# An attention layer on one core: TensorE's side job put ahead of the value products in every step

## The chip, the cores and the metric

The kernel runs on 1 core of one Trainium2 chip. The metric is the device time of one execution in microseconds (us), lower is better. A time without a unit below is in microseconds.

## The reference, cut to what matters

The input is x of 32 sequences of 256 rows of 128 numbers. There are 16 heads of 8 numbers each.

```
xn = layernorm(x)
q = rope(xn @ Wq.T + bq);  k = rope(xn @ Wk.T + bk);  v = xn @ Wv.T + bv
attn = softmax(einsum('bhqd,bhkd->bhqk', q, k) / sqrt(8))
vals = einsum('bhqk,bhkd->bhqd', attn, v)
ffn  = (fp8(xn) @ fp8(weight).T) * scales + bias          # fp8 values, f32 sums
out  = x + vals @ Wo.T + bo + ffn
```

## The kernel before

Every engine has its own program, written out by hand, and the engines meet at semaphores; nothing reorders the work. One sequence is a batch. After a lead-in that normalises and turns x, the 32 batches run one after the other, four to a round of the loop (`UNROLL = 4`, `rounds`), and each batch is cut into eight steps, s = 0 to 7, of two heads each. TensorE does three things in a step, in the order that `pe_batch` gives:

- **S, the scores** (`scores`): for the two heads of step s it computes the scores with keys on partitions into `ps_cols` (L1012), whose exponentials ScalarE takes, and in between the scores with queries on partitions into `ps_rows` (L989) for a later batch, five steps ahead (`LEAD = 5`), of which VectorE takes only the row maxima (L859). Each head has its own half of `ps_cols`, so a head's scores wait for the exponential of the head two before (`probs_ready`, in `await_cols`); a `ps_rows` bank waits for the row maxima of two steps before (`rows_reduced`). The 16 exponentials of a batch (ScalarE, L623) come two to a step.
- **V, the values** (`sum_values`, L1043): probabilities times v for heads whose exponentials are two steps old. The last V of a batch comes in step 1 of the next batch. Then ScalarE copies the sums to `valuesT` (L666), after the two exponentials of step 1; the first V of the next batch, in step 2, waits for that copy (`values_copied`).
- **D, the side job** (`side_job`): everything else that needs TensorE, one job to a step, by two tables, one for even and one for odd batches. The number tells which batch the job belongs to, counted from the present one:

```
EVEN = {1: ("turn_heads", -2), 2: ("out", -2), 3: ("k0", 4), 4: ("turn_maxima", 1), 5: ("turn_values", -1),
        6: ("k1", 4)}
ODD = {0: ("v0", 1), 1: ("turn_heads", -2), 2: ("out", -2), 3: ("v1", 1), 4: ("turn_maxima", 1),
       5: ("turn_values", -1), 6: ("q0", 5), 7: ("q1", 5)}
```

All side jobs write the same PSUM bank, `ps_side`. So every side job first waits until the one before has been read out of it, and then for its own input:

```
                if due(count := side(name, it, j) - 1):
                    pe.wait_ge(side_read, count)
```

ScalarE reads out q, k (L637), v (L657), turn_maxima (L642) and turn_heads (to `headsT`, L647), each after the two exponentials of its step, and turn_heads also after the copy to `valuesT`. VectorE reads out turn_values (L869 the reciprocal, L875 the product `heads`) and out (L894 `ffn`, L895 `attn`), each after the row maxima of its step. GpSimd, the DMA queues and the rest of VectorE's work stand outside the step's order.

Three lines of code carry the links that matter here: L1080 is turn_values, L1097 turn_heads, L1103 and L1106 are out; L1062 is q and k, L1068 is v, L1073 turn_maxima. Out needs `headsT` of the turn_heads one step before it; the job in step 6 needs the bank free of the turn_values in step 5.

Below, S6, V6 and D6 stand for the scores, the values and the side job of step 6, and so on. An "odd" or "even" batch is one that goes by the table ODD or EVEN.

Of the kernel before, what the change touches and what calls it, by code (L numbers as in the profile page):

```python
# [80 lines left out]
def attention_and_ffn(nc, tables, x, wq, bq, wk, bk, wv, bv, wo, bo, wf, bf, out):  # L81
# [5 lines left out]
    def exists(it, k):  # L87
        return not isinstance(it, int) or 0 <= UNROLL * it + k < BATCH

    def batch(it, k):  # L90
        return it * UNROLL + k
# [12 lines left out]
    def group_at(groups, it, k, s):  # L104

        return groups.get((UNROLL * it + k, s)) if lead_in(it) else None

    def side(name, it, k):

        if isinstance(it, int):  # L110
            return side_at.get((name, UNROLL * it + k), -1) + 1
        first = side_at[name, UNROLL + k]
        for r in range(1, ROUNDS - 2):
            assert side_at[name, UNROLL * r + k] == first + per_round * (r - 1)
        return it * per_round + (first - per_round + 1)

    def due(count):

        return not isinstance(count, int) or count > 0
# [15 lines left out]
    with ExitStack() as ctx:  # L135
# [803 lines left out]
        def _(pe):  # L939
            mm = nc.tensor.matmul  # L940
            def turn_group(group):
                r = group % 2
                pe.wait_ge(normalised, group + 1)
                pe.wait_ge(pool_normalised, group + 1)
                pe.wait_ge(act_normalised, group + 1)

                if due(count := group - 1):
                    pe.wait_ge(group_copied, count)
                for i in range(GROUP):
                    ins = nc.tensor.transpose(turned_rows(r, i // 4)[:, i % 4 * P:(i % 4 + 1) * P], xn[:, r, i, :],  # L950
                                              ident)
                ins.then_inc(group_turned, 1)
# [12 lines left out]
            def await_rows(it, k, s):  # L965

                ka, u = k + 1 + (s + LEAD) // 8, (s + LEAD) % 8
                if not exists(it, ka):
                    return
                done = batch(it, ka) * 8 + u  # L970
                if u == 0:
                    pe.wait_ge(stack_loaded[ka % UNROLL], (it + ka // 4 + 1) * 32)
                if isinstance(it, int) and batch(it, ka) == 0 and u == 1:

                    pe.wait_ge(group_copied, GROUPS - 1)

                if due(count := done - 1):
                    pe.wait_ge(rows_reduced, count)

            def score_rows(it, k, s, j, half):  # L980


                ka, u = k + 1 + (s + LEAD) // 8, (s + LEAD) % 8
                if not exists(it, ka):
                    return
                t, buf = u // 2, ka % UNROLL
                head = 2 * (u % 2) + j
                rows = slice(32 * head, 32 * head + 32)
                ins = mm(ps_rows[u % 2][:, j, half, :], q_stack[rows, buf, t, half * P:(half + 1) * P],  # L989
                         k_stack[rows, buf, t, :], start=True, stop=True)  # L990
                if j == 1 and half == 1:
                    ins.then_inc(rows_scored, 1)

            def await_cols(it, k, s, j):

                if not exists(it, k):
                    return
                if s % 2 == 0 and j == 0:
                    pe.wait_ge(shift_loaded[s // 2][k % 2], (it * 2 + k // 2 + 1) * 16)

                if due(count := batch(it, k) * HEADS + 2 * s + j - 1):
                    pe.wait_ge(probs_ready, count)

            def score_cols(it, k, s, j, kt):


                if not exists(it, k):
                    return
                buf, t = k % UNROLL, s // 2
                head = 2 * (s % 2) + j  # L1010
                rows = slice(32 * head, 32 * head + 32)
                ins = mm(ps_cols[:, j, kt * SEQ:(kt + 1) * SEQ], k_stack[rows, buf, t, kt * P:(kt + 1) * P],  # L1012
                         q_stack[rows, buf, t, :], start=True, stop=True)
                if kt == 1:
                    ins.then_inc(cols_scored, 1)

            def scores(it, k, s):


                await_rows(it, k, s)  # L1020
                for j in range(2):
                    await_cols(it, k, s, j)
                    for half in range(2):
                        score_cols(it, k, s, j, half)
                        score_rows(it, k, s, j, half)

            def sum_values(it, k, s):

                k, s = (k, s - 2) if s >= 2 else (k - 1, s + 6)
                if not exists(it, k):  # L1030
                    return
                buf, t, kt = k % UNROLL, s // 2, s % 2
                g, e = t // 2, t % 2
                if kt == 0:
                    pe.wait_ge(probs_ready, batch(it, k) * HEADS + 4 * t + 4)
                if s == 0:

                    if due(count := batch(it, k)):
                        pe.wait_ge(values_copied, count)
                    pe.wait_ge(side_read, side("v1", it, k - k % 2))  # L1040
                for j in range(4):
                    h = 4 * t + j
                    ins = mm(ps_values[32 * j:32 * j + 32, g * SEQ:(g + 1) * SEQ], v_pad[:, buf, kt, h, :],  # L1043
                             probs[:, h % 8, kt * SEQ:(kt + 1) * SEQ],
                             start=(e == 0 and kt == 0), stop=(e == 1 and kt == 1))
                if kt == 1:
                    ins.then_inc(values_summed, 1)
# [62 lines left out]
            def pe_batch(it, k):  # L1110
                for s in range(8):
                    scores(it, k, s)
                    sum_values(it, k, s)
                    side_job(it, k, s)
                    if group := group_at(TURN_GROUPS, it, k, s):
                        turn_group(group)

            def body(it):
                for k in range(UNROLL):
                    pe_batch(it, k)  # L1120

            rounds(pe, body)
            pe_batch(ROUNDS, 0)
            pe_batch(ROUNDS, 1)


# [39 lines left out]
```

## Time and profile before

| | before |
|---|---|
| median of 3 runs | 495.67 us (494.51 to 502.52) |
| the profiled execution, its own time | 497.53 us |
| its span, first to last instruction | 495.5 us |
| mean granted TensorE clock | 0.935 |
| TensorE (PE) busy | 426.6 us, 86% |
| VectorE (DVE) busy | 417.2 us, 84% |
| ScalarE (ACT) busy | 367.7 us, 74% |
| GpSimd (POOL) busy | 308.5 us, 62% |

The span is the time from the first to the last instruction that the hardware profiler saw. The profiled execution is one of its own, 1.86 us above the median of the others. "PEld" is TensorE's weight load, which runs beside its matmuls. Three engines are busy for most of the span, so a busy share alone does not tell which of them holds the others up.

### The profile page before, as it was taken

To read this page: it belongs to the slowest core of one execution; us is meant where nothing else is said; L and a number is where in the kernel's file an instruction comes from. 1 tells how busy PE (TensorE), PEld (TensorE's weight loads), DVE (VectorE), ACT (ScalarE), POOL (GpSimd) and SP (SyncE) were. 2 spreads that over 40 slices of the span, in tenths; PEclk is the share of its full clock that TensorE was granted. 3 is DMA by queue.
4 is the path that set the end of the run, shared out by engine and by line. 5 is a ranking of instruction groups with operands and counts; after the bars stand their busy time and mean duration, and the time that the engine had idled before them with its cause. 6 is when DMAs were issued, how large, how long until landed. Compare 5 with 4: busy or idle time off the path is not lost.

```text
span 495.5 us, 15342 instructions
## 1 busy us (share of the span) xinstructions
PE 426.6 (86%) x5004; PEld 177.7 (36%) x5004; DVE 417.2 (84%) x689; ACT 367.7 (74%) x814; POOL 308.5 (62%) x386
## 2 busy tenths in 40 slices
PE   0453889999999999999999999999999999989994
PEld 0333332334343434343333333333434343434332
DVE  4999797888889888988898988998898989889611
ACT  2555427878888878888888878888787888878881
POOL 4375473677776766677667666766776777722233
PEclk9865556999999999999999999999999999999997
DMA  8435024142414241515142332424142424130010
GB/s 239 132 105 171 2 86 119 65 131 69 131 61 142 70 146 54 159 54 156 57 135 78 116 97 90 123 75 131 62 137 75 139 77 139 56 110 23 25 44 21
DMA packets 82539, 48.34 MB, mean 98 GB/s; under 512 B 4163, under 2 KB 80326, under 8 KB 82502
## 3 DMA queue, kind: packets, MB, share of 16 engines
q1 hardware_dynamic: 74182, 43.67, 28.9%
q10 hardware_dynamic: 8320, 4.19, 3.0%
q8 instruction: 21, 0.34, 0.3%
q14 instruction: 16, 0.13, 0.1%
HBM read 26.09 MB, written 17.30 MB: 88 GB/s over the span
## 4 chain that ended last, share of the span: by engine, by line
PE 48%; DVE 13%; issue 12%; ACT 11%; DMA 5%; POOL 5%; SPq 3%; ACTq 1%; DVEq 0%; POOLq 0%
PE ps_values L1043 15%; PE ps_cols L1012 13%; ACT probs L623 9%; PE ps_side L1062 6%; PE ps_side L1068 4%; PE ps_side L1103 3%; DMA k_stack<-scratch_k 3%; PE ps_side L1080 3%; DMA xg<-in_L_attn_x 2%; DVE maxima L859 2%; DVE stats L710 2%; DVE heads L875 2%; PE ps_side L1097 1%; DVE inverse L869 1%; DVE largest L763 1%
## 5 line engine op out<-in xcount | busy, mean ns | idle before, releaser
L859 DVE TENSOR_REDUCE maxima<-ps_rows 128x4 f16<-128x1024 f32 x256 | 311.7, 1227 | 33.6 <-PE ps_rows L989 30.4
L623 ACT ACTIVATE probs<-ps_cols 128x512 f32<-128x512 f32 x512 | 278.4, 600 | 51.2 <-PE ps_cols L1012 49.3
L1043 PE MATMUL ps_values<-probs,v_pad 128*32 128x256 f32 x2048 | 164.7, 393 | 4.5 <-ACT valuesT L666 1.3
L1012 PE MATMUL ps_cols<-q_stack,k_stack 32*128 32x256 f16 x1024 | 138.8, 275 | 16.9 <-ACT probs L623 6.8
L989 PE MATMUL ps_rows<-k_stack,q_stack 32*128 32x256 f16 x1024 | 138.7, 282 | 2.9 <-ACT xnT L594 2.0
L507 POOL TENSOR_SCALAR x_magic<-x_magic 128x256 f32<-128x256 f32 x32 | 13.0, 407 | 110.8 <-DVE x_magic L909 70.0
L1012 PEld LDWEIGHTS ps_cols<-q_stack,k_stack 32*128 32x128 f16 x1024 | 42.6, 92 | 108.0 <-ACT probs L623 64.6
L1043 PEld LDWEIGHTS ps_values<-probs,v_pad 128*32 128x32 f32 x2048 | 41.3, 108 | 60.7 <-issue 60.0
L470 POOL TENSOR_TENSOR turned<-turned,table 128x512 f32<-128x512 f32 x32 | 40.7, 1273 | 9.1 <-ACT turned L637 8.9
L637 ACT ACTIVATE turned<-ps_side,bias_cols 128x256 f32<-128x256 f32 x64 | 30.4, 474 | 20.7 <-PE ps_side L1062 19.6
L989 PEld LDWEIGHTS ps_rows<-k_stack,q_stack 32*128 32x128 f16 x1024 | 41.5, 93 | 8.8 <-issue 3.4
L476 POOL TENSOR_TENSOR rotated<-turned 128x512 f32<-128x512 f32 x32 | 40.8, 1276 | 2.5
L473 POOL TENSOR_TENSOR turned<-turned,table 128x512 f32<-128x512 f32 x32 | 40.9, 1278 | 0.0
L485 POOL TENSOR_TENSOR parts<-rotated,parts 128x512 f16<-128x512 f32 x32 | 37.1, 1158 | 2.7
L526 POOL TENSOR_TENSOR result<-attn,ffn 128x256 f32<-128x256 f32 x32 | 21.5, 671 | 19.0 <-DVE attn L895 19.0
L894 DVE SCALAR_TENSOR_TENSOR ffn<-ps_side,small,bf_rows 128x256 bf16<-128x256 f32 x32 | 15.5, 484 | 20.7 <-PE ps_side L1106 20.3
L1062 PE MATMUL ps_side<-xc,wqT 128*64 128x256 f32 x128 | 23.7, 452 | 4.6 <-DMA xc<-xnT 2.1
L657 ACT COPY v_pad<-ps_side 128x128 f32<-128x128 f32 x64 | 13.9, 269 | 16.9 <-PE ps_side L1068 16.9
L513 POOL TENSOR_TENSOR x_sum<-x_clipped,x_magic 128x256 f32<-128x256 f32 x32 | 23.2, 726 | 4.7 <-POOL x_clipped L509 0.2
L1062 PE MATMUL ps_side<-xc,wkT 128*64 128x256 f32 x128 | 22.3, 428 | 3.9 <-ACT turned L637 2.0
L447 POOL TENSOR_SCALAR xn<-xg,minus_mean,rstd 128x128 f32<-128x128 f32 x24 | 11.1, 474 | 22.5 <-DVE rstd L748 22.5
L1068 PE MATMUL ps_side<-wvT,xc 128*128 128x128 f32 x128 | 23.8, 311 | 1.4 <-DVE small L881 1.3
(99 smaller groups left out, 461.9 us busy)
## 6 DMA issues: line engine op xcount, KB each, us to landing
q_stack<-scratch_q SPq DMA_DIRECT2D x32, 256.0 KB, 3.5
k_stack<-scratch_k SPq DMA_DIRECT2D x32, 256.0 KB, 3.8
xg<-in_L_attn_x ACTq DMA_DIRECT2D x8, 512.0 KB, 5.4
xc<-xnT SPq DMA_DIRECT2D x16, 256.0 KB, 2.4
scratch_q<-parts SPq DMA_DIRECT2D x16, 256.0 KB, 2.5
scratch_k<-parts SPq DMA_DIRECT2D x16, 256.0 KB, 2.5
x_rows<-in_L_attn_x SPq DMA_DIRECT2D x32, 128.0 KB, 2.1
out<-result SPq DMA_DIRECT2D x32, 128.0 KB, 2.0
```

What stands on the lines that cost most here:

```text
L470: g.tensor_tensor(turned[:, c, 1, :].rearrange("p (two w) -> p two w", two=2), q[:, ::-1], table[:, T_SIN:T_SIN + 2 * SEQ].rearrange("p (t ...
L473: g.tensor_tensor(turned[:, c, 2, :].rearrange("p (two w) -> p two w", two=2), q, cos, ALU.mult)\
L476: g.tensor_tensor(rotated[:], turned[:, c, 1, :], turned[:, c, 2, :], ALU.add).then_inc(pool_rotated, 1)
L485: g.tensor_tensor(parts[:, c, :, 1], whole, parts[:, c, :, 0], ALU.subtract).then_inc(low_cut, 1)
L623: nc.scalar.activation(probs[:, h % 8, :], ps_cols[:, h % 2, :], ACT.Exp, scale=SCALE)\
L637: ins = nc.scalar.activation(turned[:, c, 0, two * SEQ:(two + 1) * SEQ], ps_side[:, 0:SEQ], ACT.Identity, bias=bias_cols[:, two, c:c + 1])
L859: v.tensor_reduce(to, ps_rows[u % 2][:], AX.X, ALU.max, negate=True).then_inc(rows_reduced, 1)
L989: ins = mm(ps_rows[u % 2][:, j, half, :], q_stack[rows, buf, t, half * P:(half + 1) * P], k_stack[rows, buf, t, :], start=True, stop=True)
L1012: ins = mm(ps_cols[:, j, kt * SEQ:(kt + 1) * SEQ], k_stack[rows, buf, t, kt * P:(kt + 1) * P], q_stack[rows, buf, t, :], start=True, stop= ...
L1043: ins = mm(ps_values[32 * j:32 * j + 32, g * SEQ:(g + 1) * SEQ], v_pad[:, buf, kt, h, :], probs[:, h % 8, kt * SEQ:(kt + 1) * SEQ], start= ...
L1062: ins = mm(ps_side[b * P // 2:(b + 1) * P // 2, 0:SEQ], w[:, two * P // 2:(two + 1) * P // 2], xc[:, r, b * SEQ:(b + 1) * SEQ], start=True ...
L1068: ins = mm(ps_side[:, i * P:(i + 1) * P], xc[:, r, b * SEQ + i * P:b * SEQ + (i + 1) * P], wvT[:], start=True, stop=True)
```

## The change

In each step TensorE does the side job directly behind the scores, and the values last. It was scores, values, side job. Nothing is added or removed, and the programs of the other engines stay as they are.

```diff
             def pe_batch(it, k):
                 for s in range(8):
                     scores(it, k, s)
+                    side_job(it, k, s)
                     sum_values(it, k, s)
-                    side_job(it, k, s)
                     if group := group_at(TURN_GROUPS, it, k, s):
                         turn_group(group)
```

TensorE's program of steps 5 and 6 of an even batch in the loop, before. The names are output<-inputs; L1012 and L989 are the scores, of which only the last rows of a step are shown.

```order
L989 MATMUL ps_rows<-k_stack,q_stack 128x256
L1043 MATMUL ps_values<-probs,v_pad 32x256 x4
L1056 REGISTER_ALU
L1080 MATMUL ps_side<-table,valuesT 128x128 x4
...
L989 MATMUL ps_rows<-k_stack,q_stack 128x256
L1043 MATMUL ps_values<-probs,v_pad 32x256 x4
L1056 REGISTER_ALU
L1062 MATMUL ps_side<-xc,wkT 64x256 x2
```

The same steps of TensorE's program after the change.

```order
L989 MATMUL ps_rows<-k_stack,q_stack 128x256
L1056 REGISTER_ALU
L1080 MATMUL ps_side<-table,valuesT 128x128 x4
L1043 MATMUL ps_values<-probs,v_pad 32x256 x4
...
L989 MATMUL ps_rows<-k_stack,q_stack 128x256
L1056 REGISTER_ALU
L1062 MATMUL ps_side<-xc,wkT 64x256 x2
L1043 MATMUL ps_values<-probs,v_pad 32x256 x4
```

Between the two side jobs stand V6 and S6 in the old order (S6 first), and V5 and S6 in the new one (V5 first); what stood between the end of S6 and D6 now stands behind D6.

TensorE's program of steps 1 and 2 of the same loop, before: turn_heads, then out.

```order
L989 MATMUL ps_rows<-k_stack,q_stack 128x256
L1043 MATMUL ps_values<-probs,v_pad 32x256 x4
L1056 REGISTER_ALU
L1097 MATMUL ps_side<-table,heads 128x128 x2
...
L989 MATMUL ps_rows<-k_stack,q_stack 128x256
L1043 MATMUL ps_values<-probs,v_pad 32x256 x4
L1056 REGISTER_ALU
L1103 MATMUL ps_side<-woT,headsT 128x128 x2
L1106 MATMUL ps_side<-w8T,x 128x128 x2
```

And after the change.

```order
L989 MATMUL ps_rows<-k_stack,q_stack 128x256
L1056 REGISTER_ALU
L1097 MATMUL ps_side<-table,heads 128x128 x2
L1043 MATMUL ps_values<-probs,v_pad 32x256 x4
...
L989 MATMUL ps_rows<-k_stack,q_stack 128x256
L1056 REGISTER_ALU
L1103 MATMUL ps_side<-woT,headsT 128x128 x2
L1106 MATMUL ps_side<-w8T,x 128x128 x2
L1043 MATMUL ps_values<-probs,v_pad 32x256 x4
```

Out now follows S2 at once; V1, whose end lets ScalarE copy `valuesT`, has moved behind turn_heads.

## Rows read from the trace of the kernel before

**Rows 1.** The page: granted TensorE clock in 40 slices of the span, in tenths.

```profile
PEclk9865556999999999999999999999999999999997
```

**Rows 2.** Chain that ended last, steps 5 to 6: start, duration, what.

```profile
239.49 0.36 DVE inverse L869
...
239.96 0.44 DVE heads L875
```

**Rows 3.** Timeline of PE, steps 5 and 6: start, duration, line, operation, count.

```profile
238.21 0.64 PE L1043 MATMUL ps_values<-probs,v_pad 128*32 128x256 f32 x8
238.78 0.66 PE L1080 MATMUL ps_side<-table,valuesT 128*128 128x128 f32 x4
239.37 0.28 PE L1012 MATMUL ps_cols<-q_stack,k_stack 32*128 32x256 f16 x1
...
239.71 0.64 PE L1043 MATMUL ps_values<-probs,v_pad 128*32 128x256 f32 x8
240.44 0.65 PE L1062 MATMUL ps_side<-xc,wkT 128*64 128x256 f32 x4
```

**Rows 4.** Timeline of DVE, step 5.

```profile
238.35 1.23 DVE L859 TENSOR_REDUCE maxima<-ps_rows 128x4 f16<-128x1024 f32 x1 [0.41 <-PE ps_rows L989]
```

**Rows 5.** Timeline of PE, steps 1 to 3 of an odd batch, then of an even one.

```profile
244.51 0.64 PE L1043 MATMUL ps_values<-probs,v_pad 128*32 128x256 f32 x8
...
246.28 0.64 PE L1043 MATMUL ps_values<-probs,v_pad 128*32 128x256 f32 x8
246.85 0.71 PE L1103 MATMUL ps_side<-woT,headsT 128*128 128x128 f32 x4
...
247.61 0.28 PE L1012 MATMUL ps_cols<-q_stack,k_stack 32*128 32x256 f16 x1
...
257.38 0.64 PE L1043 MATMUL ps_values<-probs,v_pad 128*32 128x256 f32 x8
...
258.32 0.28 PE L1012 MATMUL ps_cols<-q_stack,k_stack 32*128 32x256 f16 x1
...
259.41 0.71 PE L1103 MATMUL ps_side<-woT,headsT 128*128 128x128 f32 x4
```

**Rows 6.** Timeline of ACT around step 1, odd batch (first row) and even batch.

```profile
245.57 0.61 ACT L666 COPY valuesT<-ps_values 128x512 f32<-128x512 f32 x1
...
258.16 0.59 ACT L666 COPY valuesT<-ps_values 128x512 f32<-128x512 f32 x1
258.64 0.38 ACT L647 COPY headsT<-ps_side 128x256 f32<-128x256 f32 x1
```

**Rows 7.** Who waited for whom: total, times, longest.

```profile
ACT turned L637 <- PE ps_side L1062: 19.6, 39, 2.4
ACT v_pad L657 <- PE ps_side L1068: 16.9, 32, 3.7
```

**Rows 8.** Timeline of ACT, steps 6 and 7.

```profile
241.14 0.47 ACT L637 ACTIVATE turned<-ps_side,bias_cols 128x256 f32<-128x256 f32 x1 [0.26 <-PE ps_side L1062]
241.51 2.15 ACT L623 ACTIVATE probs<-ps_cols 128x512 f32<-128x512 f32 x4
```

**Rows 9.** A PE wait of 1.58 us, and busy times and clock of its stretch.

```profile
441.13 0.28 PE L1012 MATMUL ps_cols<-q_stack,k_stack 32*128 32x256 f16 x1 [1.58 <-DMA k_stack<-scratch_k]
...
434.00:460.00 26.00, 23.17 (x300) 9.65 (x300) 23.20 (x30) 20.15 (x44) 7.25 (x12) 1.00 0.22 64
```

**Rows 10.** Timeline of PE at half clock: lead-in, then batch 0.

```profile
60.95 0.61 PE L989 MATMUL ps_rows<-k_stack,q_stack 32*128 32x256 f16 x4
61.59 1.22 PE L1068 MATMUL ps_side<-wvT,xc 128*128 128x128 f32 x4
...
78.40 0.39 PE L1012 MATMUL ps_cols<-q_stack,k_stack 32*128 32x256 f16 x1
...
78.95 1.08 PE L1043 MATMUL ps_values<-probs,v_pad 128*32 128x256 f32 x8
```

## The prediction

> **What bounds the kernel now.** I read the granted clock first: from the eighth slice of 40 on it is at nine tenths or more but for the last slice [rows 1], and 1.00 in a stretch late in the loop [rows 9], so the loop of 32 batches can be read at one clock. The busy shares of the table in the section on time (86, 84 and 74%) name no engine, so I went to the chain of waits, and from there to the timelines of three engines over two batches. In the chain the steps go mostly from a side job through VectorE or ScalarE back to TensorE: at step 5 it passes from turn_values to the reciprocal and to `heads` [rows 2], and D6 starts when `heads` has been written, 239.96 + 0.44 = 240.40, then 240.44 [rows 3]. So what decides in such a step is not how much TensorE has to do but what it can do while the bank `ps_side` is read out.
>
> TensorE's own pieces, start to start at full clock: V takes 0.57 (238.21 to 238.78), turn_values 0.59 (238.78 to 239.37), scores that wait for nothing 0.34 (239.37 to 239.71) [rows 3]; turn_heads 0.37 (258.32 - 257.38 - 0.57) and out 0.76 (246.85 to 247.61) [rows 5]. I take q and k at the 0.59 of turn_values, since D6 is a job of the same 4 matmul records.
>
> **The change, part by part.** It moves 0.57 us of work, V, from before each side job to behind it. TensorE has the same work between one side job and the next, so where nothing waits nothing changes: D, V, S, D, V, S takes as long as V, D, S, V, D, S. What changes is what stands between the end of a step's scores and its side job. Where the side job has to wait for something whose time hangs on the scores or the exponentials of the step before, V used to fill the wait, and now TensorE stands still with V queued behind the waiting matmul. I followed two batches, one odd and one even, step by step, with the starts of the rows and each wait put where the program has it. Two places lose.
>
> First, step 5 to 6, in every batch from 1 to 26 (turn_values starts in batch 1, and the tables have no job in step 6 after batch 26, as the batch it would serve is beyond 31). S5 ends at 238.21 in the old order [rows 3]. New: turn_values runs 238.21 to 238.80, V5 to 239.37, S6 to 239.71. The bank comes free when it did: VectorE begins the row maxima of step 5 at 238.35 [rows 4], which S5 releases and not the side job, and only then the reciprocal at 239.49 and `heads` to 240.40 [rows 2]. Turn_values, 0.57 earlier, would have been ready for it at 238.92 (in the rows the reciprocal starts 0.71 after turn_values does), which helps nothing. So D6 still starts at 240.44, where TensorE now waits 0.73 instead of 0.16. D6 takes 0.59, to 241.03, and V6 comes after, to 241.60: S7 starts **0.57 late**. Who is late next: the exponentials of step 7. They stood at 241.51, after the q/k copy of 241.14 [rows 8], and now need S7 at 241.60 plus 0.43 (239.80 after 239.37, the same distance in this step), which is 242.03: 0.52 late. So 0.05 of it was slack.
>
> Second, step 1 to 2, where out waits for `headsT`. Odd batch, S1 done at 244.51 [rows 5]. New: turn_heads to 244.88, V1 to 245.45. ScalarE copies `valuesT` 0.78 after the start of V1 at the earliest (257.38 to 258.16 [rows 5, 6]): 245.66, against 245.57 in the old order [rows 6], so 0.09 later. `headsT` follows 0.48 after (258.16 to 258.64) and takes up to 0.42, and TensorE sees it 0.06 later: out can start at 246.61. S2 is done at 246.06, so TensorE waits 0.55. Out takes 0.76, to 247.37, V2 to 247.94 (it needs `values_copied`, which is long there). S3 starts at 247.94 against 247.61 [rows 5]: **0.33 late**. In the old order V2 waited for that same copy until 246.28 [rows 5] and covered the rest, so part of the wait was already paid. Even batch, S1 done at 257.38: turn_heads to 257.75, V1 to 258.32, `valuesT` at 258.53 instead of 258.16 (+0.37, since here ScalarE was free), `headsT` seen at 259.45, out to 260.21, V2 to 260.78; S3 stood at 259.41 + 0.76 = 260.17 [rows 5]: **0.61 late**.
>
> At the other side jobs (q1, k0, v0, v1, turn_maxima, turn_heads) the bank is free before S ends also in the new order, within 0.07 at k0 and v1, which wait for VectorE's `attn` in both. There the copies out of the bank start earlier, but the exponentials behind them still wait for the next scores, which come no earlier.
>
> An odd and an even batch together: 0.57 + 0.33 + 0.57 + 0.61 = 2.08 late. Followed through, 0.15 of it is given back at the three steps where the scores waited for an exponential anyway: 1.93 per pair, 0.97 per batch.
>
> The sum: batches 1 to 26 are 13 pairs, 13 x 1.93 = 25.1. Batches 27 to 31 have only the second place, three odd and two even: 3 x 0.33 + 2 x 0.61 = 2.2. At the end the last V1 comes behind a turn_heads: 0.37. Against it, the one wait of 1.58 for the loaded keys in batch 28 [rows 9] is likely gone, since each batch now leaves the loads more time: -1.6. Together +26.1. The profiled execution took 497.53, so it would take 523.6; from the median of the runs, 495.67, **521.8 us**, 5.3% slower. Two per cent, about what a measurement of this kernel can tell from no change, is 9.9 us.
>
> One price has no row: a side job right behind scores, and V right behind a side job. The nearest rows are at half clock: scores to V 0.55 (78.40 to 78.95), scores to a v job 0.64 (60.95 to 61.59, there held by ScalarE) [rows 10]. So at most 0.09 more per side job at half clock, 0.045 at full; nothing excludes as much less. 14 side jobs in a pair, 13 pairs: 182 x 0.045 = 8, up or down. I take 0. The Trainium skill, TensorEngine Tiling (Array Packing), Tiling Modes, Key Properties, says that a change of tiling mode drains TensorE. By it a step would have three such changes in either order and this term would be 0, as taken; no row here shows the pair by itself.
>
> **The rivals.** (a) *Faster or even: the copies lead.* ScalarE waited 19.6 for q and k and 16.9 for v [rows 7], on average 0.5 each, less than the 0.57 by which these jobs now come earlier. If these waits set the pace, up to 36.5 comes back, and with the 27.7 of losses the time is 495.67 + 27.7 - 36.5 = 487. It decides as soon as the exponentials that follow a copy have their scores ready before the copy ends. Against it: in step 7 the exponentials started at 241.51 [rows 8], and their scores (S7 at 241.03 [rows 3]: D6 plus 0.59) allowed 241.46; so such a wait is worth 0.05, not 0.5. It ends on the other side from my forecast. (b) *Half of it.* Only step 6 loses, since there VectorE's chain hangs on the scores alone, while in step 2 the copy to `valuesT` finds ScalarE earlier and the lag is made up at step 3, where TensorE waits for `attn` in both orders: 26 x 0.52 = 13.5, less 1.6: 507.6. For it: in the odd batch the margin is only 0.33. Against: in the even batch it is V1 itself that comes later. (c) *The clock falls.* If waits of 0.7 in every batch let the clock drop to the lower of its levels, 1.2 GHz, a V takes 1.08 [rows 10] instead of 0.64 [rows 3], and 0.44 x 8 steps x 30 batches is 106 for V alone: over 600. Against: after a wait of 1.58 the stretch still shows a granted clock of 1.00, the level of 2.4 GHz [rows 9]. The Trainium skill, TensorE: Matmul & The Clock Gate, "A second HAM failure mode", tells of short idle times between groups of matmuls that make the clock swing; by it (c) would come true, and the trace so far does not agree.
>
> **How the numbers follow.** Forecast, both places lose: 0.70. (b): 0.13. (a), or no change: 0.13. (c): 0.02. Something slower still (the two bounds above both against it): 0.02. The forecast's own range is 521.8 less 8 and less 4 (some rounds of the loop hold an extra ScalarE wait that the new waits may hide), and plus 8: 510 to 530. To hold 8 in 10 it reaches to (b) and a little beyond: 506 to 531. Slower by over 2% (above 505.6): 0.70 + most of (b) + 0.04, 0.81. Within 2%: 0.13. Faster by over 2% (under 485.8): only the far end of (a), 0.06.
>
> **What the profile would show.** Right: the weight load of L1062 waits for VectorE's `heads` some 0.5 longer in each of 26 batches (some 15 us more in total), L1103 waits for ScalarE's `headsT` in nearly every batch by 0.5 to 0.8; ScalarE's waits for L1062 and L1068 shrink but its waits for `ps_cols` grow by as much; the distance from one turn_values to the next grows by about 0.97. Wrong in the first term: D6 starts sooner after `heads` than S6 plus 0.7, that is VectorE takes turn_values before its row maxima are done. Wrong in the second: out starts at once behind S2. Wrong altogether: the exponentials of step 7 or 3 start no later against the step before, so TensorE had slack that these two batches do not show. A granted clock below 1.00 in the middle of the span would show (c).

## The result: 4.9% slower

| | before | after |
|---|---|---|
| median | 496.33 us (494.51 to 502.52, 5 runs) | 519.46 us (517.66 to 523.97, 5 runs) |
| ratio to before | | 1.049, 95% interval 1.046 to 1.052 |
| profiled execution, its own time | 497.53 us | 523.97 us |
| its span | 495.5 us | 522.1 us |

The forecast was 521.8 within 506 to 531. Two slow executions among those of the experiments, 519.13 of the first mixed order and 518.54 of the fourth, are left out of the medians and ratios. The page of the profile after: TensorE's busy time is what it was (425.4 us, 426.6 before) and its share is lower, so the same work stands further apart. The clock row answers to [rows 1].

```profile
PE 425.4 (81%) x5004; PEld 174.1 (33%) x5004; DVE 426.6 (82%) x689; ACT 372.4 (71%) x814; POOL 307.3 (59%) x386
...
PEclk9999957999999999999999999999999999999976
```

TensorE's timeline after, steps 5 to 7 of an odd batch (it answers to [rows 3], which is an even one): start, duration, line and tile, and in brackets the idle time ahead of it and what ended it.

```profile
262.52 0.66 PE L1080 MATMUL ps_side<-table,valuesT 128*128 128x128 f32 x4
263.11 0.64 PE L1043 MATMUL ps_values<-probs,v_pad 128*32 128x256 f32 x8
263.68 0.28 PE L1012 MATMUL ps_cols<-q_stack,k_stack 32*128 32x256 f16 x1
...
264.75 0.65 PE L1062 MATMUL ps_side<-xc,wqT 128*64 128x256 f32 x4 [0.67 <-DVE heads L875]
265.33 0.64 PE L1043 MATMUL ps_values<-probs,v_pad 128*32 128x256 f32 x8
265.90 0.28 PE L1012 MATMUL ps_cols<-q_stack,k_stack 32*128 32x256 f16 x1
```

VectorE in the same step (it answers to [rows 2, 4]).

```profile
262.66 1.23 DVE L859 TENSOR_REDUCE maxima<-ps_rows 128x4 f16<-128x1024 f32 x1 [0.27 <-PE ps_rows L989]
263.80 0.35 DVE L869 RECIPROCAL inverse<-ps_side 128x32 f32<-128x32 f32 x1
264.27 0.42 DVE L875 TENSOR_TENSOR heads<-ps_side,inverse 128x256 f32<-128x256 f32 x1
```

D6 starts 2.23 after the scores of step 5 end (264.75 - 262.52), which is the 2.23 of before (240.44 - 238.21 in [rows 3]): the row maxima, the reciprocal and `heads` stand where they stood. TensorE now stands still ahead of D6 for 0.67, with V6 queued behind it.

Step 1 to 3 of an even batch on TensorE, after (answers to the last three of [rows 5]).

```profile
269.64 0.64 PE L1043 MATMUL ps_values<-probs,v_pad 128*32 128x256 f32 x8
270.22 0.28 PE L1012 MATMUL ps_cols<-q_stack,k_stack 32*128 32x256 f16 x1
...
271.38 0.68 PE L1103 MATMUL ps_side<-woT,headsT 128*128 128x128 f32 x4 [0.76 <-ACT headsT L647]
...
272.11 0.64 PE L1043 MATMUL ps_values<-probs,v_pad 128*32 128x256 f32 x8
272.68 0.28 PE L1012 MATMUL ps_cols<-q_stack,k_stack 32*128 32x256 f16 x1
```

And ScalarE there (answers to [rows 6]).

```profile
270.42 0.59 ACT L666 COPY valuesT<-ps_values 128x512 f32<-128x512 f32 x1 [0.45 <-PE ps_values L1043]
270.91 0.38 ACT L647 COPY headsT<-ps_side 128x256 f32<-128x256 f32 x1
```

The copy to `valuesT` now waits 0.45 for V1, 0.78 after V1's start as before; `headsT` follows; and out waits 0.76 for it. The waits over the whole run, after, say the same: in the kernel before, the matmuls of L1103 and L1062 waited 1.2 for `headsT` and 0.9 for `heads` in all.

```profile
PE ps_side L1103 <- ACT headsT L647: 19.6, 32, 1.0
...
PE ps_side L1062 <- DVE heads L875: 16.6, 25, 0.7
...
ACT turned L637 <- PE ps_side L1062: 14.2, 27, 2.5
...
ACT v_pad L657 <- PE ps_side L1068: 7.2, 2, 6.4
```

Against [rows 7], ScalarE waits 15.1 less for q, k and v (19.6 to 14.2 and 16.9 to 7.2). What it saved there it lost ahead of the exponentials:

```profile
ACT probs L623 <- PE ps_cols L1012: 77.5, 138, 2.1
```

That was 49.3, so 28.2 more, nearly twice the 15.1.

### The profile page after: what moved, and what is told of

Same layout as the page of the kernel before. It is cut to its first block, busy times and chain, and to the rows that moved or that the text cites. A ratio compares the mean times of both kernels' runs of the same rounds, so it can differ in the third digit from the quotient of the medians.

```text
span 522.1 us, 15342 instructions
## 1 busy us (share of the span) xinstructions
PE 425.4 (81%) x5004; PEld 174.1 (33%) x5004; DVE 426.6 (82%) x689; ACT 372.4 (71%) x814; POOL 307.3 (59%) x386
## 4 chain that ended last, share of the span: by engine, by line
PE 51%; issue 15%; DVE 15%; ACT 13%; DMA 3%; ACTq 1%; SPq 1%; DVEq 0%; POOL 0%; POOLq 0%
PE ps_values L1043 16%; PE ps_cols L1012 15%; ACT probs L623 9%; PE ps_side L1062 7%; PE ps_side L1103 4%; PE ps_side L1068 4%; DVE maxima L859 4%; ACT headsT L647 2%; DVE heads L875 2%; DVE inverse L869 2%; PE ps_side L1097 2%; DVE stats L710 1%; DMA bf_rows<-in_L_ffn_bias 1%; DVE largest L763 1%; PE ps_rows L989 1%
## 5 line engine op out<-in xcount | busy, mean ns | idle before, releaser
L1043 PE MATMUL ps_values<-probs,v_pad 128*32 128x256 f32 x2048 | 167.5, 395 | 0.3
L1012 PE MATMUL ps_cols<-q_stack,k_stack 32*128 32x256 f16 x1024 | 136.7, 276 | 12.2 <-ACT probs L623 5.7
L989 PE MATMUL ps_rows<-k_stack,q_stack 32*128 32x256 f16 x1024 | 135.9, 280 | 6.9 <-DVE maxima L859 4.9
L1012 PEld LDWEIGHTS ps_cols<-q_stack,k_stack 32*128 32x128 f16 x1024 | 41.4, 92 | 146.3 <-ACT probs L623 87.5
L989 PEld LDWEIGHTS ps_rows<-k_stack,q_stack 32*128 32x128 f16 x1024 | 40.3, 93 | 12.2 <-DVE maxima L859 7.7
L637 ACT ACTIVATE turned<-ps_side,bias_cols 128x256 f32<-128x256 f32 x64 | 30.4, 474 | 14.8 <-PE ps_side L1062 14.2
L1103 PE MATMUL ps_side<-woT,headsT 128*128 128x128 f32 x128 | 22.9, 303 | 19.6 <-ACT headsT L647 19.6
L1062 PE MATMUL ps_side<-xc,wqT 128*64 128x256 f32 x128 | 23.2, 444 | 11.4 <-DVE heads L875 8.2
L1062 PE MATMUL ps_side<-xc,wkT 128*64 128x256 f32 x128 | 22.3, 428 | 11.9 <-DVE heads L875 8.4
L894 DVE SCALAR_TENSOR_TENSOR ffn<-ps_side,small,bf_rows 128x256 bf16<-128x256 f32 x32 | 15.5, 484 | 20.1 <-PE ps_side L1106 19.6
L1103 PEld LDWEIGHTS ps_side<-woT,headsT 128*128 128x128 f32 x128 | 17.5, 198 | 28.2 <-ACT headsT L647 28.2
L666 ACT COPY valuesT<-ps_values 128x512 f32<-128x512 f32 x32 | 18.7, 586 | 8.5 <-PE ps_values L1043 8.5
```

The costliest lines, as they stand in the source:

```text
L637: ins = nc.scalar.activation(turned[:, c, 0, two * SEQ:(two + 1) * SEQ], ps_side[:, 0:SEQ], ACT.Identity, bias=bias_cols[:, two, c:c + 1])
L1062: ins = mm(ps_side[b * P // 2:(b + 1) * P // 2, 0:SEQ], w[:, two * P // 2:(two + 1) * P // 2], xc[:, r, b * SEQ:(b + 1) * SEQ], start=True ...
L1103: mm(ps_side[:, half * P:(half + 1) * P], headsT[:, half * P:(half + 1) * P], woT[:], start=True, stop=True)
```

## The experiments

The theory: V used to cover the time between the end of a step's scores and the moment at which the side job may start, and the time is lost at steps 6 and 2 alone. The main rival in the first four runs: the order itself costs TensorE a little at every side job. The edits to TensorE's order are all in the same lines of `pe_batch`. A time is the median, and a ratio, with its 95% interval, is to runs of the kernel before on the same chip.

**Four mixed orders.** The edit, with the condition of the first:

```diff
                     scores(it, k, s)
-                    side_job(it, k, s)
-                    sum_values(it, k, s)
+                    if s == 6:
+                        sum_values(it, k, s)
+                        side_job(it, k, s)
+                    else:
+                        side_job(it, k, s)
+                        sum_values(it, k, s)
```

The condition is `s == 2` in the second, `s in (2, 6)` in the third and `s in (1, 2, 6)` in the fourth.

> The changed order in every step but step 6, which has its values ahead of its side job again. Cover theory (V no longer fills the wait for the bank or for headsT, and only steps 6 and 2 lose): step 6 gets its cover back, 26 x 0.52 = 13.5 off the 519.5 of the changed kernel, 506. L1062 waits for heads about as long as before, L1103 still waits for headsT in every batch. Order-cost theory (a side job right behind scores, or values right behind a side job, costs TensorE itself some 0.11 at each of some 210 jobs, which makes the 23): 26 jobs go back, 516 to 517. Copies-lead theory (rival a): no clear forecast, 506 to 519.

> The changed order in every step but step 2. Cover theory: out is hidden behind V2 again, but V1 still stands behind turn_heads, so the copy to valuesT is late by 0.09 in odd and 0.37 in even batches and V2 waits for it: of 15 x 0.33 + 15 x 0.61 = 14.1 about 7 come back, 512. L1103 waits for headsT hardly at all. Order-cost theory: 30 jobs go back, 516. Rival (b) (step 2 never cost anything): 519.

> The changed order in steps 0, 1, 3, 4, 5 and 7 only. Cover theory: both losing places are covered again, what stays is the late valuesT, 15 x 0.46 = 6.9, less some 4 that turn_maxima gave back in the changed kernel (turn_maxima and the values together 0.74 there against 0.88 before): 496.3 + 6.9 - 4 = 499. Order-cost theory: 56 of 210 jobs go back, 513. Copies-lead theory: with the losses gone the earlier copies of k0, q1, v0 and v1 show as a gain over the kernel before, 480 or less.

> The changed order in steps 0, 3, 4, 5 and 7 only; steps 1, 2 and 6 as before the change. Cover theory: no loss is left and the 4 of turn_maxima stay, 492. Order-cost theory: 86 of 210 jobs go back, 510. Copies-lead theory: 470 to 480.

Measured: 511.49 (1.028, 1.020 to 1.036), 529.21 (1.065, 1.059 to 1.071), 520.67 (1.047, 1.041 to 1.054) and 511.43 (1.033, 1.024 to 1.042). None came as the cover theory had it. The fourth came near the 510 of a cost per job, but the second and third lie 13 and 8 above that theory's 516 and 513, and the second is slower than the changed kernel, which no theory had. The waits of the second kernel show what these numbers had left out.

```profile
PE ps_side L1062 <- DVE heads L875: 17.2, 26, 0.7
...
PE ps_side L1062 <- DVE attn L895: 8.7, 13, 0.8
PE ps_side L1068 <- DVE attn L895: 8.0, 14, 0.6
...
PE ps_side L1103 <- ACT headsT L647: 1.5, 2, 1.0
```

The wait for `headsT` is gone, as the theory says, but a new one of 16.7 (1.3 in the changed kernel) stands at step 3, where `attn` has to be read out of the bank. Out is now behind V2 and the next job ahead of V3, so between them stands S3 alone: a mixed order has a **seam**. From the old order to the new one the cover between two side jobs is S; within either order it is V and S; from new to old V, S and V. In the first kernel the seam is at step 7, where q1 waits for the q0 of step 6 (3.1 in the changed kernel); its waits:

```profile
PE ps_side L1062 <- ACT turned L637: 7.0, 18, 1.1
```

So these four runs don't weigh the two places against each other. They speak against a cost per job, since putting back 30 of the jobs made the kernel slower by 10, but with the seams in them they do not rule it out; the next three kernels do. The copies-lead rival (a) has nothing here either: no mixture fell under the kernel before.

**Two places without a seam, and their sum.** The first has the condition `s in (6, 7)`; there is no side job next to its seam from step 7 to step 0. The second keeps the changed order and swaps two of ScalarE's jobs in step 1; the third has both.

```diff
                     exponential(it, k, 2 * s + 1)
-                    if s == 1:
-                        copy_values(it, k - 1)
...
                     side_job(it, k, s)
+                    if s == 1:
+                        copy_values(it, k - 1)
```

> The changed order in steps 0 to 5, the order of before in steps 6 and 7, so that no side job in the changed order comes one step behind one in the old order (from step 7 to step 0 there is an even batch's step 7 without a job, or an even batch's step 0 without one). Cover theory with the seam (between two side jobs stand V, S and V where the order goes from new to old, and S alone where it goes from old to new, which is what the four kernels before showed): only step 6 is changed against the changed kernel and no seam is bare, so 13.5 come off its 519.5, 506. L1062 waits for heads in all as in the kernel before (11.6 on the weight load, 0.9 on the matmul), L1103 for headsT as in the changed one (28 and 20). Spread theory (part of the loss is spent at every step because V comes later): 513 or more.

> The changed order throughout, and ScalarE copies headsT ahead of valuesT in step 1. Cover theory: the second losing place goes (out has headsT at the end of S2), 14 off 519.5, 505 to 506; L1103 waits for headsT near 0; VectorE's heads still hold up step 6. Spread theory, or headsT not being what step 2 lost: 515 or more.

> Both edits of the two kernels before this one. Cover theory: no loss is left, 519.5 - 13.5 - 14 = 492, which would be under the kernel before by some 4 (what turn_maxima saves in the changed order, 0.14 in each of 30 batches). Spread theory: 508 or more.

Measured: 507.81 (1.021, 1.017 to 1.025), 508.75 (1.024, 1.021 to 1.028) and 498.44 (1.004, 1.001 to 1.007). So step 6 (put back with step 7) is worth 11.7 of the 519.46, step 2 10.7, and both together 21.0 of the 23.1. In the first the matmuls of L1062 wait 0.9 for `heads`, in the second those of L1103 0.5 for `headsT`. The spread theory (513, 515, 508 or more) falls. So does the cost per job: the second kernel leaves TensorE's order as it is and gains 10.7, and the third keeps the changed order in six steps of eight and is 0.4% above the kernel before. The third missed its 492 by 6: the 4 that I gave to turn_maxima do not exist (the 0.88 of before that I compared with holds a wait for an exponential; unhindered, V and turn_maxima take 0.76 there, from 249.56 to 250.32, and 0.73 after, from 260.98 to 261.71), and a wait that the expectation left out is in its waits:

```profile
PE ps_side L1068 <- DVE attn L895: 4.5, 14, 0.3
...
PE ps_side L1062 <- DVE attn L895: 3.2, 10, 0.4
```

These are 7.7 in all, where the kernel before has 0.8. Out now starts 1.56 (odd batch, 245.10 to 246.66) and 1.27 (even, 258.13 to 259.40) after the end of S1, where it was 2.34 and 2.03, but VectorE still takes the row maxima of step 2 first, and D3 has one V less between out and itself.

**VectorE takes turn_values first.** The changed order with `headsT` first, and:

```diff
-                    row_maxima(it, k, s)
-                    side_job(it, k, s)
+                    if s == 5:
+                        side_job(it, k, s)
+                        row_maxima(it, k, s)
+                    else:
+                        row_maxima(it, k, s)
+                        side_job(it, k, s)
```

> The changed order throughout, headsT first as in the kernels before, and VectorE takes turn_values out of the bank ahead of the row maxima in step 5, not behind. Cover theory: D6 can start 0.65 sooner, since turn_values is written 0.57 sooner in the changed order and is no longer queued behind 1.13 of row maxima; the maxima of step 5 come 1.3 later, just in time for S7. Some 12 off the 505.5 of headsT first, 494, if VectorE has the slack; 505 or more if the late maxima hold up the scores instead (a wait of L989 for the maxima would show it). Spread theory: 510 or more.

Measured: 502.85 (1.015, 1.009 to 1.020), 5.9 under `headsT` first. The matmuls of q and k wait 0.8 for `heads` instead of 17.2 (all 26 long waits are gone), so it was the place in VectorE's queue, and not the work, that held the bank. By the medians half of the expected 12 is missing. The four executions lie from 499.91 to 506.24, and the traced one is the fastest. In it the scores (L1016 here, the lines are shifted by 4) wait for the late maxima, a wait that the kernel with `headsT` first does not have:

```profile
PE ps_cols L1016 <- DVE maxima L859: 5.7, 17, 0.6
```

They also wait 5.7 for loaded keys (`k_stack`), against 0.2. How much of the missing 6 each of the two took is not shown.

**One part alone.** From the other side: the order of before, and step 6 alone changed (`if s != 6` for the values first); then steps 0 and 1 alone changed (`if s >= 2`); then steps 0 to 2, with `headsT` first.

> The order of before in every step but step 6, which alone has its side job ahead of its values. Cover theory: this is the first losing place by itself, since between D5 and D6 only S6 is left to cover the wait for heads, exactly as much as the changed order leaves (V5 is done before D5 instead of behind it, and D5 starts 0.57 later, but heads comes when it did): 26 x 0.52 = 13.5 over the 496 of before, 509 to 510; the matmuls of L1062 wait for heads some 17 in all. If the 12 that undoing it gave came from step 7 or from the number of jobs moved, at most 3, 499.

> The changed order in steps 0 and 1 only, that of before in steps 2 to 7. Cover theory: V1 behind turn_heads makes the copy to valuesT late by 0.09 in odd and 0.37 in even batches, V2 waits for it, and out behind V2 finds headsT ready: 15 x 0.46 = 6.9 over before, 503. If V1 is not what made step 2 lose in even batches, 496.

> The changed order in steps 0 to 2, that of before in steps 3 to 7, and ScalarE copies headsT ahead of valuesT. Cover theory: out finds headsT at the end of S2, V2 no longer waits 0.2 for valuesT as it did before the change, and D3 has V2, S3 and V3 to cover the wait for VectorE's attn, which cost 0.25 to 0.4 at step 3 in the kernel with headsT first in steps 0 to 5: 30 x 0.19 off the 496.3 of before, 491. If the gain is lost because VectorE, not TensorE, sets the pace there, 496 to 498.

Measured: 512.52 (1.028, 1.025 to 1.032), 503.11 (1.014, 1.007 to 1.020) and **494.13 (0.992, 0.988 to 0.995)**, beside 498.00 of the kernel before. Step 6 alone costs 14.5, and of the waits of TensorE's matmuls only one grew by more than 1.5: 17.2 for `heads` instead of 0.9, as in the second mixed order. Steps 0 and 1 alone, which is V1 behind turn_heads and in odd batches V0 behind v0, cost 5.1 by the medians, 6.9 by the ratio (0.0138 x 498), which was the number expected. From one turn_values to the next, a plain even batch takes 0.36 longer (12.90 against 12.54) and an odd one 0.07 (12.99 against 12.92), where 0.37 and 0.09 were expected.

The last kernel is 0.8% under the kernel before. Its matmuls show why: out follows S2 at once (246.54 + 0.32), V2 follows out with no wait for `valuesT`, and V3 stands ahead of D3 again, so that D3 does not wait for `attn`.

```profile
246.54 0.28 PE L1012 MATMUL ps_cols<-q_stack,k_stack 32*128 32x256 f16 x1
...
246.86 0.71 PE L1103 MATMUL ps_side<-woT,headsT 128*128 128x128 f32 x4
...
247.61 0.64 PE L1043 MATMUL ps_values<-probs,v_pad 128*32 128x256 f32 x8
248.18 0.28 PE L1012 MATMUL ps_cols<-q_stack,k_stack 32*128 32x256 f16 x1
...
249.17 0.71 PE L1068 MATMUL ps_side<-wvT,xc 128*128 128x128 f32 x4
```

It gained 3.9 of the 5.7 that 0.19 in 30 batches would give. Its scores wait 6.3 for loaded keys, against 3.4 before, which is enough to have taken the rest; no run tried it.

**The loop by itself.** The medians come from several chips and hold stretches of lower clock, so here is what the traces give between the starts of turn_values: one round of four batches in the middle of the loop, at a granted clock of 1.00.

| kernel | a round | against before |
|---|---|---|
| before | 51.63 | |
| changed | 55.00 | +3.37 |
| steps 6 and 7 put back | 53.09 | +1.46 |
| `headsT` first | 53.88 | +2.25 |
| both | 51.96 | +0.33 |
| `headsT` first, turn_values first | 52.22 | +0.59 |
| step 6 alone changed | 53.79 | +2.16 |
| steps 0 and 1 alone changed | 52.48 | +0.85 |
| steps 0 to 2, `headsT` first | 51.28 | -0.35 |

The two repairs add up: 1.91 and 1.12 a round are 3.03, and both together give 3.04 of the 3.37. Letting VectorE take turn_values first gains 1.66 a round, 10.8 in the 6.5 rounds of batches 1 to 26, so in this trace most of the expected 12 is there; the executions of up to 506.24 were not traced.

## Where the prediction was right and where not, point by point

*The bound* (what TensorE can do while the bank is read out): right, and the seams of the mixed orders show it a second time, at places that the prediction did not name.

*First place, step 6*, 0.57 a batch, 13.5 to 14.8 in all: 11.7 by putting it back, 14.5 by changing it alone (12.4 and 14.0 by the rounds of the loop). Shown from both sides. In the trace D6 is where it was, and S7 comes 3.38 after the end of S5 (262.52 to 265.90), where it came 2.82 after (238.21 to 241.03), 0.56 later. The longer wait stands elsewhere than forecast: on the matmuls of L1062, 16.6 instead of 0.9, while their weight loads wait 19.8 instead of 11.6, 8.2 more where some 15 stood.

*Second place, step 2*, 14.1 with its V1: 10.7 by letting `headsT` go first (8.4 by the rounds). That lays bare a wait for `attn` of 8.9 on the matmuls of step 3, where the changed kernel has 1.3, which is more than what is missing. In the even batch out was to start 2.07 after S1's end (259.45 - 257.38), and S3 3.40 after (260.78 - 257.38); after, it is 2.10 and 3.40 (from 269.28 to 271.38 and 272.68; from the end of `headsT` to out's start it took 0.09, 271.29 to 271.38, where 0.06 stood). That V1 is what makes even batches later than odd ones is shown by the run with steps 0 and 1 alone.

*A pair of batches*, 1.93 late: the starts of turn_values tell, in batches of the loop after,

```profile
207.52 0.66 PE L1080 MATMUL ps_side<-table,valuesT 128*128 128x128 f32 x4
221.13 0.66 PE L1080 MATMUL ps_side<-table,valuesT 128*128 128x128 f32 x4
234.85 0.66 PE L1080 MATMUL ps_side<-table,valuesT 128*128 128x128 f32 x4
248.80 0.66 PE L1080 MATMUL ps_side<-table,valuesT 128*128 128x128 f32 x4
262.52 0.66 PE L1080 MATMUL ps_side<-table,valuesT 128*128 128x128 f32 x4
```

an even batch of 13.61, an odd one of 13.72, the even one at the loop's round of 13.95, and an odd one of 13.72. Before, the same four were 12.54, 12.92, 13.25 and 12.92. So a plain pair is 27.33 against 25.46, 1.87 late, where 1.93 stood.

*The sum*, 26.1, against 23.1 by the medians and 24.3 by the ratio (0.049 x 496.33): the **term that was mis-sized is the loss of batches 1 to 26, above all at the loop's round**. From the first turn_values to the twenty-seventh the trace before takes 335.67 (95.97 to 431.64) and the one after 356.95 (97.43 to 454.38), so 21.3 more where 25.1 stood. The even batch at its start is 0.70 late against 1.07 in a plain one (13.95 - 13.25 and 13.61 - 12.54), 0.37 less in each round, some 2.4 in the 6.5 rounds of 26 batches. The prediction had put up to 4 of it into its range and 0 into the sum. By the rows of these batches 0.15 of the 0.37 is gone by the end of S1, and 0.13 between there and S3, where V2 used to wait 0.27 for the copy to `valuesT` (233.05 before) and now stands behind out; no run tried this by itself. The plain pairs, 0.06 short each, make another 0.8.

The profiled execution took 523.97, next to the 523.6 that the prediction gave for it, and that is luck. The 3.8 missing in batches 1 to 26 were made up ahead of them (1.5, where 0 stood, and the first turn_values comes anywhere from 95.01 to 97.88 in the thirteen traces) and behind them (3.9, where 1.0 stood). Of the 3.9, 2.85 lie in one stretch from turn_values to turn_values (468.77 to 480.19 before, 491.17 to 505.44 after), in which the granted clock was 1.00 before and 0.76 after.

*The wait for the loaded keys* was to go (-1.6): the matmul waits of L1012 for `k_stack`, 3.4 in all before, are no longer in the list of waits, and one weight load waits 0.4. Right, and three shorter ones (at 105.22, 131.17 and 389.47 before, 1.8 in all) went too, which can be part of what is missing in batches 1 to 26.

*The price without a row*: D starts 0.20 after the last score matmul starts (268.96 + 0.12 to 269.28 after), as V did (239.51 to 239.71 before), and V takes its 0.57 behind turn_heads (269.64 to 270.22, 0.58) as ahead of it. So 0, as taken. The Trainium skill, TensorEngine Tiling (Array Packing), Tiling Modes, says that a change of tiling mode drains TensorE; by it, with three such changes in a step in either order, the term is 0, and these rows agree.

*The rivals*: (a) falls, as ScalarE's shorter waits for q, k and v came back as longer ones ahead of the exponentials (15.1 less, 28.2 more, where the prediction had as much). (b) falls by the run with `headsT` first. (c) falls for the loop of the changed kernel: the granted clock is 1.00 in every stretch of 26 us from 96 to 460, though TensorE now stands still for 0.5 to 0.8 twice in each batch. It does fall at the end, as said, and in some other traces for a moment within the loop: in the first three mixed orders and the one with steps 0 and 1 alone, one or two batches show 0.89 and take 1.0 to 1.2 longer. What sets that off is not shown. One stretch of the changed kernel:

```profile
252.00:278.00 26.00, 23.18 (x304) 9.21 (x296) 22.28 (x28) 20.44 (x45) 18.18 (x22) 1.00 0.33 101
```

## What to carry to other kernels

In a queue that is served in order, work that needs nothing belongs between a job that fills a shared buffer and the next job that must wait for it to be read; moved behind the waiting job, it is lost one for one as soon as the wait is longer than what is left. The time of the wait is set by the reader's queue, so look there for what releases it: finishing the writer earlier gave nothing while the reader still had its row maxima, or a copy, to do first. And an experiment that mixes two orders makes seams of its own: count what stands between two neighbours at every border before a run is read as the price of one place.

## What the runs showed that was not expected

VectorE taking turn_values ahead of its maxima freed all 26 waits at step 6 and made two others: TensorE's scores waited 5.7 for maxima that came 1.4 late (1.51 after turn_values started, 238.50 to 240.01, instead of 0.13), through the two `ps_rows` banks, and 5.7 for loaded keys. And the order of two copies on ScalarE, 0.48 and 0.26 from start to start (258.16, 258.64, 258.90 before), was worth 10.7 in the changed order.
